# Two layers of attention and mixture: new orders of both loops, the up product turned, the last stage on three engines

## What was changed

1. The lists of both loops, on all engines, and the PSUM bank tables are reordered; the work of a step is the same. Some pieces also move to another step ahead.
2. In the tile loop, the expert's `W1` blocks are the stationary operand and the turned rows the moving one, so the hidden layer comes out turned. VectorE copies the expert's `W1` (128x512) and its bias (128x4) to a fixed place for each tile; ScalarE applies bias and gelu from PSUM in four 128x128 activations. The four turns of the hidden blocks, the 128x512 bias addition and the 128x512 copy are gone. GpSimd no longer copies the row index before the store.
3. In the last stage ScalarE weights the first result and normalises, GpSimd adds the first result, VectorE weights and adds the second one and takes the statistics. The two results of a row now lie side by side in memory, and one load brings both for a group.

```diff
         DQ = Skewed(NULLS.after, D_ORDER, 3, -3)
-        TILE_ORDER = [(2, "HT", 0), (0, "T", 3), (3, "Y", -1), (1, "H", 2)]
-        F1 = Skewed(DQ.after, TILE_ORDER, 5, -1, TILES)
+        TB = BankUse(DQ.after, ["b1T"], 1)
+        TILE_ORDER = [(3, "Y", -1), (0, "T", 2), (1, "H0", 1), (2, "H1", 1)]
+        F1 = Skewed(TB.after, TILE_ORDER, 4, -1, TILES)
...
 # PE, tile loop
-            def t_up(s, e):
-                b = fill(pe, F1, "H", s, ["T"])
-                filled(F1, "H", nc.tensor.matmul(b[:, :], t_inT[:, s.parity, :], f_w1[:, e, :], start=True, stop=True))
-
-            def t_hidden_turn(s):
-                pe.wait_ge(t_hidden_ready, s.times(1, 1))
-                b = fill(pe, F1, "HT", s)
-                for c in range(FCH):
-                    done = turn(b[:, c * T:(c + 1) * T], t_hidden[:, s.parity, c * 128:(c + 1) * 128], 128)
-                filled(F1, "HT", done)
+            def t_up(s):
+                pe.wait_ge(tile_w1_ready, s.times(1, 1))
+                for half in range(2):
+                    b = fill(pe, F1, f"H{half}", s, ["T"] if half == 0 else [])
+                    for c in range(2 * half, 2 * half + 2):
+                        done = nc.tensor.matmul(b[:, c % 2 * T:(c % 2 + 1) * T], tile_w1[:, s.parity, c * 128:(c + 1) * 128], t_inT[:, s.parity, :],
+                                                start=True, stop=True)
+                    filled(F1, f"H{half}", done)
...
 # ACT, tile loop
+                for half in range(2):
+                    b = read(act, F1, f"H{half}", s)
+                    for c in range(2 * half, 2 * half + 2):
+                        done = nc.scalar.activation(t_hiddenT[:, s.parity, c, :], b[:, c % 2 * T:(c % 2 + 1) * T],
+                                                    ACT.Gelu_apprx_tanh, bias=tile_bias[:, s.parity, c:c + 1])
+                    drained(F1, f"H{half}", done)
...
 # DVE, tile loop
-                drained(F1, "H", nc.vector.tensor_tensor(t_hidden[:, s.parity, :], b[:, :], t_b1[:, e, :], ALU.add))
-            def t_hidden_turned(s):
-                copy(F1, "HT", s, t_hiddenT[:, s.parity, :, :], lambda b: b[:, :].rearrange("p (c t) -> p c t", c=FCH))
+                nc.vector.tensor_tensor(tile_bias[:, s.parity, :], f_b1T_of[:, e, :], ones[:, 0:FCH], ALU.mult).then_inc(tile_bias_ready, 1)
+                nc.vector.tensor_copy(tile_w1[:, s.parity, :], f_w1[:, e, :]).then_inc(tile_w1_ready, 1)
...
 # last stage: ACT (gate, normalise), POOL (first addition), DVE (second addition, statistics)
+                    done = nc.scalar.activation(picks, picks, ACT.Copy, scale=choice_w[:, g * GROUP + j, 0:1])
+                    done = nc.scalar.activation(x_j, x_j, ACT.Identity, scale=f_rstd[:, g % 2, j:j + 1], bias=f_shift[:, g % 2, j:j + 1])
+                nc.gpsimd.tensor_tensor(group_of(X, g), group_of(X, g), group_picks(g)[:, 0::2, :], ALU.add).then_inc(first_added, 1)
+                    done = nc.vector.scalar_tensor_tensor(x_j, group_picks(g)[:, 2 * j + 1, :], choice_w[:, g * GROUP + j, 1:2], x_j,
+                                                          ALU.mult, ALU.add)
...
 # one of the lists, DVE in the D loop, its first pieces
             def d_half(h):
+                maxima(h(0), 0)
+                project(h(-1))
+                choose(h(-3), 2)
+                aggregate(h(2), FRONT)
...
                 v_copy(h(0))
-                p_copy(h(-2), 3)
-                choose(h(-3), 4)
-                squared_norms(h(1), "k")
-                x4_norm(h(-1))
```

More of the change, by code:

```diff
@@ L480, in taken, with picks_landed, group_picks, group_of @@
             engine.wait_ge(bank_drained[use.bank(name)], use.earlier(name, i) + 1)
+        def picks_landed(engine, g):
+            if g % 4 < 2:
+                engine.wait_ge(all_picked_ready[g % 4], 16 * (g // 4 + 1))
+            else:
+                engine.wait_ge(tile_loaded[g % 4 - 2], 16 * (TILES // UNROLL) + 16 * (g // 4 + 1))
+        def group_picks(g):
+            return all_picked[g // 4][:, g % 4 * 2 * GROUP:(g % 4 + 1) * 2 * GROUP, :]
+        def group_of(tensor, g):
+            return tensor[:, g * GROUP:(g + 1) * GROUP, :]
         block = ctx.enter_context(nc.Block())
@@ L577, in tile_step @@
             def tile_step(h):
-                load_tile(h(5))
+                load_tile(h(4))
             F1.run(sp, tile_step)
             out_v = out.rearrange("(i j) t d -> i t j d", j=GROUP)
-            with sp.Fori(0, NGROUPS) as i:
-                sp.wait_ge(f_done, i + 1)
-                sp.dma_start(out_v[i, :, :, :], X[:, bass.ds(i * GROUP, GROUP), :]).then_inc(stored, 16)
+            for g in range(NGROUPS):
+                sp.wait_ge(f_done, g + 1)
+                sp.dma_start(out_v[g, :, :, :], group_of(X, g)).then_inc(stored, 16)
             sp.wait_ge(stored, 16 * (E + NGROUPS))
@@ L796, in d_half @@
             def d_half(h):
+                d_rsqrt(h(2), FRONT)
                 pick(h(3))
-                d_rsqrt(h(-1), MIDDLE)
-                inverse_norms(h(1), "k")
+                normalise_probs(h(0), 0)
                 null_probs(h(0), 0)
-                unit_length(h(1), 1)
-                normalise_probs(h(0), 0)
-                x_offset(h(-1))
[L804 to L812, removed]
+                d_rsqrt(h(-2), BACK)
+                unit_length(h(1), 2)
+                normalise_probs(h(0), 1)
+                keep(h(-2))
+                d_rsqrt(h(3), MIXED)
+                null_probs(h(0), 1)
+                unit_length(h(1), 3)
+                x_offset(h(-1))
+                inverse_norms(h(2), "k")
+                unit_length(h(2), 1)
+                unit_length(h(2), 0)
                 spread_rows(h(-3))
-                keep(h(-2))
+                inverse_norms(h(2), "q")
+                d_rsqrt(h(0), MIDDLE)
             pool.wait_ge(choices_ready, 1)
@@ L821, in keep_index @@
                 read(pool, F1, "T", s)
-                nc.gpsimd.tensor_tensor(tile_rows[:, s.some(1)], t_in[:, s.parity, D:D + 1], ones[:, 0:1], ALU.mult).then_inc(t_index_kept, 1)
+                nc.gpsimd.tensor_copy(tile_rows[:, s.some(1)], t_in[:, s.parity, D:D + 1]).then_inc(t_index_kept, 1)
             def store_rows(s):
-                if s.start >= UNROLL:
-                    pool.wait_ge(tile_stored[s.parity], s.halved(16))
                 taken(pool, F1, "Y", s)
[L829 to L833, removed]
+                pool.wait_ge(t_index_kept, s.times(1, 1))
+                nc.gpsimd.tensor_tensor(tile_waits[:, s.some(1)], ones[0:1, 0:1], ones[0:1, 0:1], ALU.mult)
+                nc.gpsimd.indirect_dma_start(results_of, bass.IndirectOffsetOnAxis(ap=tile_rows[:, s.some(1)], axis=0),
                                              t_out[:, s.parity, :], None).then_inc(tile_stored[s.parity], 16)
@@ L838, in tile_step, with add_first, group_rsqrt @@
             def tile_step(h):
-                keep_index(h(3))
+                keep_index(h(2))
                 store_rows(h(-1))
[L842 to L852, removed]
+            F1.run_straight(pool, tile_step)
+            def add_first(g):
+                pool.wait_ge(gated, g + 1)
+                nc.gpsimd.tensor_tensor(group_of(X, g), group_of(X, g), group_picks(g)[:, 0::2, :], ALU.add).then_inc(first_added, 1)
+            def group_rsqrt(g):
+                if g >= UNROLL:
+                    pool.wait_ge(f_done, g - UNROLL + 1)
+                pool.wait_ge(f_var_ready, g + 1)
+                mean, var = (f_mean_var[:, g % 2, :, n:n + 1].rearrange("p j a -> p (j a)") for n in range(2))
+                nc.gpsimd.tensor_tensor(f_var_eps[:, g % 2, :], var, eps5_group[:], ALU.add).then_inc(f_rstd_steps, 1)
+                pool.wait_ge(f_rstd_steps, 4 * g + 1)
+                nc.gpsimd.tensor_tensor(f_rstd[:, g % 2, :], f_var_eps[:, g % 2, :], minus_half[:, 0:GROUP], ALU.pow).then_inc(f_rstd_steps, 1)
+                pool.wait_ge(f_rstd_steps, 4 * g + 2)
+                nc.gpsimd.tensor_tensor(f_shift[:, g % 2, :], mean, f_rstd[:, g % 2, :], ALU.mult).then_inc(f_rstd_steps, 1)
+                pool.wait_ge(f_rstd_steps, 4 * g + 3)
+                nc.gpsimd.tensor_tensor(f_shift[:, g % 2, :], zero_group[:], f_shift[:, g % 2, :], ALU.subtract).then_inc(f_rstd_steps, 1)
+            for g in range(NGROUPS + 2):
+                if g < NGROUPS:
+                    add_first(g)
+                if g >= 2:
+                    group_rsqrt(g - 2)
         @block.scalar
@@ L966, in a_half @@
             def a_half(h):
+                a_qk_copy(h(-2), 3)
+                a_qk_copy(h(-2), 0)
+                a_v_copy(h(-3))
+                a_x_turned(h(-1))
+                ctx_norm_row(h(-4))
+                a_qk_copy(h(-2), 2)
+                a_p_copy(h(-3), 1)
+                x1_turned(h(-4))
                 a_p_copy(h(-3), 0)
-                a_p_copy(h(-3), 1)
-                a_qk_copy(h(-2), 3)
+                x1_side(h(-4))
```

(170 more changed lines are left out.)

318 lines of the change are left out of this document (126 added, 192 removed), and 21 rows, old and new, of tables (A_ORDER, D_ORDER).

## The computation

```python
# all f32; x (32, 128, 128), ctx (32, 128, 96)
x = _layernorm(x + _L0_attn_ref(...))    # 16 heads of 64, softmax of 128x128
x = _layernorm(x + _L0_xattn_ref(...))   # cosines between x and ctx
x = _layernorm(x + _L0_ffn_ref(...))     # 8 experts, top 2, capacity 256 rows an expert
x = _layernorm(x + _L1_attn_ref(...))    # unit q and k, alibi, causal, 2 null keys
x = _layernorm(x + _L1_xattn_ref(...))   # 16 heads of 8 over ctx
x = _layernorm(x + _L1_ffn_ref(...))     # 8 experts, top 2, no capacity limit

def _L1_ffn_ref(x, W1, b1, W2, b2, Wr, br):
    scores = xf @ Wr + br
    _, top_idx = jax.lax.top_k(scores, K)
    mask = jax.nn.one_hot(top_idx, E, dtype=scores.dtype).sum(-2) > 0
    router_weights = jax.nn.softmax(jnp.where(mask, scores, -jnp.inf), axis=-1)
    h = jax.nn.gelu(jnp.einsum('td,edp->etp', xf, W1) + b1[:, None, :])
    y = jnp.einsum('etp,epd->etd', h, W2) + b2[:, None, :]
    out = jnp.einsum('te,etd->td', router_weights, y)
```

## Where the time went without the edit

| what | value |
|---|---|
| time, median of 3 runs | 1812.43 us (1811.62 to 1814.4) |
| the profiled execution's own time | 1811.47 us |
| its span in the trace | 1809.7 us |
| PE, DVE, ACT, POOL busy | 85%, 81%, 69%, 63% of the span |
| chain that ended last, by engine | PE 19%, DVE 18%, issue 13%, POOL 8% |

### Its profile

How to read it: one execution, slowest core, us unless ns; L and a number is a source line. 1 busy time by engine, 2 the same in 40 slices (tenths; PEclk the granted TensorE clock), 3 DMA queues, 4 the chain that set the end, 5 groups by cost and what they waited for, 6 DMA issues and landing times.

```text
span 1809.7 us, 48585 instructions
## 1 busy us (share of the span) xinstructions
PE 1532.3 (85%) x13589; PEld 1217.4 (67%) x13590; DVE 1460.8 (81%) x4710; ACT 1244.1 (69%) x4793; POOL 1138.9 (63%) x2246
## 2 busy tenths in 40 slices
PE   2999999999992869888898898898898997589970
PEld 2888888888872746676676676676676675366650
DVE  1588888898885259999999999999999886566657
ACT  2777777777761359988988988988988885122210
POOL 3457777777774066677777777767767663366652
PEclk9999999999995889999999999999999997699995
DMA  5500000000001150000000000000000000111123
GB/s 176 111 12 15 14 17 17 17 17 17 16 9 52 29 153 16 15 17 12 16 15 12 16 14 13 16 14 13 16 14 13 13 8 7 42 49 49 50 62 116
DMA packets 76622, 58.62 MB, mean 32 GB/s; under 512 B 20928, under 2 KB 68192, under 8 KB 76256
## 3 DMA queue, kind: packets, MB, share of 16 engines
q1 hardware_dynamic: 55280, 33.11, 6.9%
q0 software_dynamic: 8448, 17.35, 4.2%
q10 hardware_dynamic: 12784, 6.94, 1.3%
HBM read 35.83 MB, written 19.44 MB: 31 GB/s over the span
## 4 chain that ended last, share of the span: by engine, by line
PE 19%; DVE 18%; issue 13%; POOL 8%; DMA 1%; ACT 1%; DVEq 0%; POOLq 0%; SPq 0%; ACTq 0%
PE bank L1883 5%; PE bank L2304 4%; PE bank L2292 3%; PE bank L2178 3%; DVE probs L1548 2%; POOL picked L726 2%; DVE summed L1462 2%; DVE x L1451 2%; DVE probs L1532 2%; DVE neg_top L1540 2%; POOL lists L790 2%; POOL d_rstd L714 1%; DVE neg_top L1555 1%; POOL staged_x L779 1%; DVE norm L1482 1%
## 5 line engine op out<-in xcount | busy, mean ns | idle before, releaser
L1017 ACT ACTIVATE probs<-probs,neg_top 128x130 f32<-128x130 f32 (+1 forms) x1024 | 398.5, 401 | 7.7 <-DVE neg_top L1555 3.8
L1883 PE MATMUL bank<-ident,probs 128*128 128x128 f32 x1624 | 252.8, 280 | 47.0 <-issue 19.6
L1883 PEld LDWEIGHTS bank<-ident,probs 128*128 128x128 f32 x1624 | 187.5, 143 | 72.9 <-issue 41.6
L907 ACT ACTIVATE probs<-bank,neg_top 128x128 f32<-128x128 f32 x512 | 181.8, 380 | 43.9 <-DVE neg_top L1177 43.9
L1017 ACT ACTIVATION_READ_ACCUMULATOR probs<-probs,neg_top 128x1 f32 x1024 | 204.2, 199 | 0.0
L1160 DVE COPY pT<-bank 128x512 f32<-128x512 f32 (+2 forms) x272 | 153.6, 565 | 36.4 <-PE bank L1883 35.5
L664 POOL TENSOR_TENSOR probs<-probs,inv_sum 128x512 f32<-128x512 f32 x128 | 135.1, 1065 | 36.1 <-DVE inv_sum L1186 35.3
L1136 ACT ACTIVATE o<-o 128x512 f32<-128x512 f32 x72 | 45.4, 630 | 148.2 <-DVE o L1792 148.2
L764 POOL TENSOR_TENSOR probs<-probs,inv_sum 128x512 f32<-128x512 f32 x128 | 131.0, 1045 | 25.5 <-DVE inv_sum L1567 25.5
L2104 PE MATMUL bank<-d_wkv,xT 128*128 128x512 f32 x256 | 135.9, 615 | 1.9 <-ACT oT L1042 1.5
L1160 DVE COPY oT<-bank 128x512 f32<-128x512 f32 x136 | 99.4, 731 | 36.0 <-PE bank L1883 27.8
(11 more groups left out here) (353 smaller groups left out, 4899.5 us busy)
## 6 DMA issues: line engine op xcount, KB each, us to landing
f_w<-in_L_ffn_W SPq DMA_DIRECT2D x32, 256.0 KB, 5.5
probs<-lists SPq DMA_DIRECT2D x72, 64.5 KB, 1.8
f_w<-results_of ACTq DMA_DIRECT2D x16, 256.0 KB, 3.9
ctx_in<-in_ctx SPq DMA_DIRECT2D x64, 48.0 KB
xin<-in_x SPq DMA_DIRECT2D x32, 64.0 KB, 1.8
rows_in<-t_b SPq DMA_DIRECT2D x1, 2048.0 KB, 13.4
xin<-X SPq DMA_DIRECT2D x32, 64.0 KB, 2.1
t_b<-in_L_ffn_b SPq DMA_DIRECT2D x1, 2048.0 KB
```

The lines of the kernel that those rows point to most:

```text
L907: done = nc.scalar.activation(probs[:, g, k, 0:T], b[:, j * T:(j + 1) * T], ACT.Exp, bias=neg_top[:, g, k:k + 1], accum_out=row_sum[:, g, ...
L1017: done = nc.scalar.activation(probs[:, unit % 2, k, first:], sims[:, unit % 2, k, first:], ACT.Exp, bias=neg_top[:, unit, k:k + 1], accum_ ...
L1883: return nc.tensor.transpose(out, src, ident[0:k, 0:k])
```

## Timing with the edit

Faster: a run takes 3.5% less time than it did.

The changed kernel takes 1749.83 us (median of four, 1742.6 to 1754.63) against 1812.03 us, a ratio of 0.9651 with a 95% interval of 0.9616 to 0.9686. The profiled executions have spans of 1809.7 and 1747.6 us.

| from, to | before | after | difference |
|---|---|---|---|
| start, last store of rows in the A loop | 574.9 us | 590.2 us | +15.3 |
| then to the first turn that prepares the D loop (mixture 0) | 47.3 | 46.2 | -1.1 |
| then to the first tile's load (D loop) | 933.7 | 886.0 | -47.7 |
| then to the last tile's store (tile loop) | 200.9 | 182.6 | -18.3 |
| then to the end (last stage) | 52.9 | 42.6 | -10.3 |

A forecast was written before the change was run, and what follows sets the result against it. TensorE was taken to bound the A and tile loops; in the D loop VectorE, ScalarE and TensorE were all near 90% busy. 1812.4 us less 12 (D loop), 40 (tile loop) and 15 (last stage): about 1745 us, range 1715 to 1772.

The forecast's parts named there:

- The bound before it: D loop: an order without a gap on VectorE would save 7.7%, about 60 us of some 780.
- With three engines near 90% I expect a fifth of that.: D loop: a fifth of the about 60 us that VectorE without gaps would save, put at 12 us.
- shorter ones might add to the gain: D loop: VectorE's own instructions, shortened by keeping them clear of GpSimd's, could lift the saving above 7.7%; no size given.
- forecast at 0 give or take 3 us: A loop: TensorE busy 100.00 of 100 us, so a new order can't shorten it; 3 us either way at its ends.
- forecast at 40 us: Tile loop, bound by TensorE: 0.55 us saved for each of 72 tiles, 40 us in all.
- 0.61 us for four turns: Tile loop: four of the five turns, which hold 0.76 us in the chain, go and save 0.61 us a tile.
- The rest of the period, gaps in issue, stays: Tile loop: what remains of the 2.64 us period is unchanged, leaving about 2.07 us a tile.
- 0.89 was carried over: Tile loop: the down product's 0.89 us in the old chain; the up product gets its shape, 0.03 us more.
- forecast at 15 us: Last stage: 12 us from shorter group steps less the longer pipeline, and 3 more from loads in longer pieces.
- against 14: Last stage: seven steps from group to group, each 2.0 us shorter, from 4.8 to 2.8 us.
- the longer pipeline: Last stage: two more steps that the pipeline then needs give back some 2 us.
- longer pieces of the loads: Last stage: loading in longer pieces saves 3 us more.

## Looking back

### Why the time came out inside the range, and which steps were wrong

The forecast was 1745 us, 1715 to 1772, and the kernel takes 1749.8 us, down from 1812.0. The sum is good by luck, because errors cancel: the D loop gave four times what was forecast, and the three other parts gave less or took time.

**The main cause is the D loop, and in it one piece of GpSimd's list.** The forecast had 12 us for it. Its new orders alone brought the old kernel from 1812.2 to 1760.9 us. And with nothing changed but the place of GpSimd's indirect store of the listed rows, moved most of a step later, the old kernel took 1756.8 us. In the old list GpSimd stood 2.2 us in each step for VectorE's row numbers, then ran the two stores, some copies, two indirect loads and the reciprocal root of a norm, and VectorE stood 1.40 us a step for that root. It was a ring: VectorE's numbers, GpSimd's in-order list, the normed x that VectorE computes from the root, VectorE's next pieces. The D step fell from 26.83 to 25.19 us with the store moved, and is 25.01 us in the changed kernel. The new lists put the store behind the unit lengths too, and GpSimd's wait for the row numbers fell from 31.3 us in 14 steps to 2.6 us in 16 steps.

The step of the forecast that failed: "With three engines near 90% I expect a fifth of that." The bound before it held (60 us for a VectorE without gaps, 48 measured; 64 us with the loop's own 31 steps of 26.83 us in place of the 780 us), but the fifth rested on busy shares. The three shares near 90% were not three limits: with the store alone moved, VectorE's busy time in 400 us rose from 372 to 392 us, ScalarE's from 359 to 384 and TensorE's from 355 to 378. One ring had kept all three idle. Its mark is in the trace of the kernel before, VectorE idle 21.0 us in 15 steps with one releaser, and the forecast didn't look for it. The mark alone is not the cure: with only GpSimd's root put ahead of its two indirect loads the wait went and the old kernel took 1861.6 us, since VectorE then waited for the loaded rows.

**The shared port.** Some VectorE instructions were held up while GpSimd ran long products beside them, and the forecast allowed that shorter ones might add to the gain. VectorE's x and its first weighted sum of the loaded rows did fall from 0.77 and 1.06 us to 0.32 and 0.35 us. But with those two pieces alone moved away from the products in the old kernel, held time gone, it took 1809.8 us against 1812.2 (at a granted clock of 0.97 in the loop), and with GpSimd's store moved as well, x alone put apart made it 9 us slower (1766.2 against 1756.8 us, at 1.00). The store's 54 us came with x still held up (0.72 us), so the gain does not need the port. The Trainium skill, page "SBUF — State Buffer", section "SBUF: two separate sides", says that the shared pair is an exclusive lock, held by whichever of the two engines starts first for its whole instruction; a VectorE instruction needs it in a two-port mode, or with two SBUF inputs against a GpSimd instruction that reads SBUF. The lengths in the traces agree in size (x up to 1.20 us beside a product of 1.04 us, 0.34 us when apart), while the order of the starts does not show who held the lock: that x is recorded 0.07 us before the product. The held instructions even stood on the old kernel's chain of waits; made short, they only let VectorE arrive sooner and stand for TensorE (0.95 us a step with the store moved and x apart).

**The A loop, forecast at 0 give or take 3 us, took 15.3 us more.** Its steady part is as forecast: TensorE 99.97 of 100 us. The miss is the start. The new order frees the buffer of x a step later (the third load of x goes out at 44.7 us in place of 31.2), so the burst of weights and zero fills behind it pushed the next one to 72.1 us (61.2 before), and TensorE stood 14.8 us. With the fills alone issued a step later in the changed kernel, the loop ended at 574.8 us, as in the old one, and the time fell by 15 us to 1730.3. The forecast never looked at the loads around the reordered pieces.

**The tile loop, forecast at 40 us, gave 18.3 us.** The mechanism was right, the size was off: 2.42 us a tile in place of 2.07. Three terms were mis-sized. First, 0.61 us for four turns came from a tile whose five turns took 0.76 us; the next tile's took 0.55, and TensorE's busy time of 2.39 us a tile, less 0.89 and 0.86 for the two products, leaves 0.64 for five, so about 0.51 for four. Second, "The rest of the period, gaps in issue, stays" left 0.14 us for gaps, while TensorE's idle was 0.25 us a tile before and is 0.35 us now (13.1 us in 37 tiles). Third, the down product takes 1.04 to 1.15 us in the chain where 0.89 was carried over; why stays open. With TensorE's loads of the expert's number left out and one fixed expert's weights in every down product, a tile took 2.11 us and the kernel 1721.9 us: 0.31 us a tile is that load. Whether the old kernel's gaps (0.8 to 0.9 us ahead of the turns in every second pair of tiles, 0.2 us or less in the others) were the same load was not tried; if they were, only the growth of the idle time, 0.10 us a tile, counts against the forecast.

**The last stage, forecast at 15 us, gave 10.3 us.** VectorE was relieved as forecast, and GpSimd now sets a group with one addition of 1.26 us, a root of 1.02 us and three small ones, 3.02 us in all. The seven steps from group to group came out as forecast, 14.6 us (33.6 to 19.05 us) against 14, as the first additions run ahead. The two terms beside them were off: the first statistics came 2.8 us later after the last tile's store, and the end 1.5 us later after the last statistics, which is the longer pipeline, 4.3 us in place of 2. And nothing of the 3 us put down for longer pieces of the loads is seen in that.

What stays open: why the pieces moved on VectorE let TensorE's clock fall, and whether a list exists that turns the time freed at the port into a shorter step; moving the held-up sum was tried only in runs whose clock fell or in which GpSimd's root was moved too. No run put the store back to its old place in the new lists. That their gain has the same cause is argued from the equal steps (25.01 and 25.19 us) and from GpSimd's wait, which fell with them.

### What to carry to other kernels

Where several in-order engines each stand at 90%, don't divide the idle tenth among them: follow one step's chain all the way round, and look for a piece that waits for another engine with urgent work queued behind it. Moving that piece can be worth as much as a search over all lists, and curing the waits that it causes downstream one by one can be worth nothing, or less. After a reorder, look at the loads that its pieces release. And before a gap is carried over into a sum, measure it over many rounds, not in one.

### What the runs showed that was not expected

- A swap of two neighbouring pieces of GpSimd's list (the root ahead of the two indirect loads), on an engine that is busy 72% of the time, made the kernel 2.8% slower (1861.6 us): the root now waited for VectorE's statistics with the loads behind it. TensorE's granted clock in the D loop was 0.95 there, and its share in the loss stays open.
- Moving two pieces of VectorE's list (x and the first sum), on top of GpSimd's moved store, took TensorE's granted clock to 0.50 (1.2 of 2.4 GHz) for six microseconds of a step. In the three microseconds before it began to fall, TensorE was busy 0.43, 0.77 and 0.80 of each. From 1000 to 1400 us the clock was 0.94 in place of 1.00, and the kernel took 1808.2 us.
- TensorE's load of the expert's numbers for a pair of tiles into its registers comes with a gap of 0.69 us between matmuls (13.1 us in 19 gaps; 0.87 us for the weight loads), and leaving it out gave 0.61 us a pair. In that gap the trace names ScalarE as releaser, whose gelu happens to end 0.12 us earlier. VectorE's own load of such numbers takes 1.19 us.
